# Second attention of a four-layer network on one core: four groups of heads, or one row of 32 steps

### What is the reference?

```python
q = layernorm(x)                      # [8, 112, 512]
Q = q @ Wq.T + bq                     # 16 heads of 32
K = ctx @ Wk.T + bk                   # ctx: [8, 375, 512]
V = ctx @ Wv.T + bv
attn = softmax(Q K^T / sqrt(32))      # per batch and head: [112, 375]
x = x + tanh(g_xattn[1]) * ((attn V) @ Wo.T + bo)
```

### Which lines change?

The four groups become one row of 32 steps (group times batch), written out without loops. A step does the scores of its batch, projects its batch's values, turns its probabilities, projects the output of the step before, projects the keys of the next step's batch, and mixes. The sixth and the eighth step of a group also project one half of the next group's queries. Keys and values go through two PSUM banks that the transposes use as well (4 and 5); the values in SBUF are kept for two steps, no longer for a whole group. On ScalarE all four exponentials of a step come before its four copies. The output bias is added to `x` on GpSimd, no longer on VectorE. Each weight is loaded under a semaphore of its own as soon as its last use in the group is done. The diff follows with most removed lines left out; they stand above.

```diff
         def sb(n, shape):
             return ctx.enter_context(nc.sbuf_tensor(f"l1w_{n}", shape, F32))
...
+        self.q_loaded, self.k_loaded, self.v_loaded, self.o_loaded = s.sems(
+            "l1w", "q_loaded", "k_loaded", "v_loaded", "o_loaded")
         self.q = sb("q", [128, KD, 128])
         self.k = sb("k", [128, KD, 128])
         self.v = sb("v", [128, KD, 128])
         self.o = sb("o", [128, D])
...
+    def load_q(self, sp, d, g):
+        sp.dma_start(self.q[:, :, :], d["l1_w_qT"][g]).then_inc(self.q_loaded, 16)
+    def load_k(self, sp, d, g):
+        sp.dma_start(self.k[:, :, :], d["l1_w_kT"][g]).then_inc(self.k_loaded, 16)
+    def load_v(self, sp, d, g):
+        sp.dma_start(self.v[:, :, :], d["l1_w_vT"][g]).then_inc(self.v_loaded, 16)
+    def load_o(self, sp, d, g):
+        sp.dma_start(self.o[:, :], d["l1_w_oT"][g]).then_inc(self.o_loaded, 16)
     def load_first(self, sp, d):
...
+        self.load_q(sp, d, 0)
+        self.load_k(sp, d, 0)
+        self.load_v(sp, d, 0)
+        self.load_o(sp, d, 0)
 def heads_attention_stage(nc, s, d, w):
...
+    N = NG * B
     VB = 128
     with ExitStack() as ctx:
         def sb(n, shape, dt=F32):
             return ctx.enter_context(nc.sbuf_tensor(f"l1a_{n}", shape, dt))
...
+        (const, o_added, k_done, k_copied, q_done, q_copied, v_done, v_copied, s_done, max_done, shift, e_done,
+         pt_done, pt_copied, z_done, inv_done, z_scaled, y_done, y_added) = s.sems(
+            "l1a", "const", "o_added", "k_done", "k_copied", "q_done", "q_copied", "v_done", "v_copied",
             "s_done", "max_done", "shift", "e_done", "pt_done", "pt_copied", "z_done", "inv_done",
...
+            "z_scaled", "y_done", "y_added")
         b_q = sb("b_q", [128, NG])
         b_k = sb("b_k", [128, NG])
...
         b_v = sb("b_v", [TT, D])
         b_o = sb("b_o", [TOK, D])
         kT = sb("kT", [128, B * T])
...
+        v = sb("v", [TT, 2, KT, VB])
         qT = sb("qT", [128, NT])
         p = sb("p", [TOK, 2, GH, T])
         top = sb("top", [TOK, 2, GH])
         inv = sb("inv", [VB, TOK])
         zT = sb("zT", [VB, 2, TOK])
         block = ctx.enter_context(nc.Block())
...
+        bank_k, bank_v = s.bank[4], s.bank[5]
         z_sum, z_total = s.bank[6][:, 0:TOK], s.bank[6][:, TOK:2 * TOK]
+        def halves(h):
+            return slice(h * HALF, (h + 1) * HALF)
+        def query_of(i):
+            g, b = i // B, i % B
+            if g + 1 < NG and b in (5, 7):
+                return g + 1, (b - 5) // 2
+            return None
         @block.sync
         def _(sp):
             sp.dma_start(b_k[:, :], d["l1_b_k"]).then_inc(const, 16)
             sp.dma_start(b_v[:, :], d["l1_b_v"].partition_broadcast(TT)).then_inc(const, 16)
             sp.dma_start(b_o[:, :], d["l1_b_o"].partition_broadcast(TOK)).then_inc(const, 16)
...
+            for g in range(1, NG):
+                sp.wait_ge(q_done, 2 * g)
+                w.load_q(sp, d, g)
+                sp.wait_ge(k_done, g * B)
+                w.load_k(sp, d, g)
+                sp.wait_ge(v_done, g * B)
+                w.load_v(sp, d, g)
+                sp.wait_ge(y_done, g * B)
+                w.load_o(sp, d, g)
+        @block.gpsimd
+        def _(pool):
+            pool.wait_ge(const, 64)
+            pool.tensor_scalar(b_o[:, :], b_o[:, :], s.tanh_g[0:TOK, 1:2], None, ALU.mult).then_inc(o_added, 1)
+            pool.wait_ge(o_added, 1)
+            for b in range(B):
+                pool.tensor_tensor(s.x[:, b, :], s.x[:, b, :], b_o[:, :], ALU.add).then_inc(o_added, 1)
         @block.tensor
         def _(pe):
...
+            def query(g, h, bank):
+                pe.wait_ge(w.q_loaded, 16 * (g + 1))
+                for k in range(KD):
+                    mm = pe.matmul(bank[:, 0:HALF], w.q[:, k, :], s.xnT[:, k, halves(h)],
+                                   start=(k == 0), stop=(k == KD - 1))
+                mm.then_inc(q_done, 1)
+            def keys(i):
+                g, b = i // B, i % B
+                pe.wait_ge(w.k_loaded, 16 * (g + 1))
+                for k in range(KD):
+                    mm = pe.matmul(bank_k[:, 0:T], w.k[:, k, :], s.ctxT[:, k, b * T:(b + 1) * T],
+                                   start=(k == 0), stop=(k == KD - 1))
+                mm.then_inc(k_done, 1)
+            def values(i):
+                g, b = i // B, i % B
+                pe.wait_ge(w.v_loaded, 16 * (g + 1))
+                for t in range(KT):
+                    for k in range(KD):
+                        mm = pe.matmul(bank_v[0:TT, t * VB:(t + 1) * VB],
+                                       s.ctxT[:, k, b * T + t * TT:b * T + (t + 1) * TT], w.v[:, k, :],
+                                       start=(k == 0), stop=(k == KD - 1))
+                mm.then_inc(v_done, 1)
+            def scores(i):
+                g, b = i // B, i % B
+                pe.wait_ge(k_copied, i + 1)
+                pe.wait_ge(q_copied, 2 * g + 1 + b // (B // 2))
+                if i:
+                    pe.wait_ge(e_done, i * GH)
                 for j in range(GH):
                     r = HD1 * j
                     pe.matmul(s.bank[j][0:TOK, 0:T], qT[r:r + HD1, b * TOK:(b + 1) * TOK],
                               kT[r:r + HD1, b * T:(b + 1) * T], start=True, stop=True).then_inc(s_done, 1)
...
+            def turn(i, j):
+                n = i * GH + j
+                pe.wait_ge(e_done, n + 1)
+                if j == 1:
+                    pe.wait_ge(v_copied, i + 1)
+                if j >= 2:
+                    pe.wait_ge(pt_copied, n - 1)
                 for t in range(KT):
                     mm = pe.transpose(s.bank[4 + n % 2][0:TT, t * TOK:(t + 1) * TOK],
...
+                                      p[:, i % 2, j, t * TT:(t + 1) * TT], s.ident[0:TOK, 0:TOK])
                 mm.then_inc(pt_done, 1)
...
+            def mix(i):
+                pe.wait_ge(pt_copied, (i + 1) * GH)
+                pe.wait_ge(v_copied, i + 1)
+                if i:
+                    pe.wait_ge(z_scaled, i)
                 for t in range(KT):
                     for j in range(GH):
                         r = HD1 * j
...
+                        pe.matmul(z_sum[r:r + HD1, :], v[:, i % 2, t, r:r + HD1], pT[:, i % 2, t, j, :],
                                   start=(t == 0), stop=(t == KT - 1))
                 for t in range(KT):
                     for j in range(GH):
                         r = HD1 * j
...
+                        mm = pe.matmul(z_total[r:r + HD1, :], s.ones[0:TT, 0:HD1], pT[:, i % 2, t, j, :],
                                        start=(t == 0), stop=(t == KT - 1))
                 mm.then_inc(z_done, 1)
...
+            def project(i):
+                pe.wait_ge(w.o_loaded, 16 * (i // B + 1))
+                pe.wait_ge(z_scaled, i + 1)
+                if i:
+                    pe.wait_ge(y_added, i)
+                pe.matmul(s.bank[7][0:TOK, :], zT[:, i % 2, :], w.o[:, :], start=True, stop=True).then_inc(y_done, 1)
+            query(0, 0, s.bank[6])
+            query(0, 1, s.bank[7])
+            keys(0)
+            for i in range(N):
+                scores(i)
+                if i and query_of(i - 1):
+                    g, h = query_of(i - 1)
+                    pe.wait_ge(q_copied, 2 * g + h + 1)
+                values(i)
+                if i == 0:
+                    pe.wait_ge(q_copied, 2)
+                for j in range(GH):
+                    turn(i, j)
+                if i:
+                    project(i - 1)
+                if query_of(i):
+                    pe.wait_ge(pt_copied, i * GH + 4)
+                    query(*query_of(i), bank_v)
+                if i + 1 < N:
+                    pe.wait_ge(pt_copied, i * GH + 3)
+                    keys(i + 1)
+                mix(i)
+            project(N - 1)
         @block.scalar
         def _(act):
             act.wait_ge(const, 64)
...
+            def copy_query(g, h, bank):
+                act.wait_ge(q_done, 2 * g + h + 1)
+                act.activation(qT[:, halves(h)], bank[:, 0:HALF], ACT.Identity, bias=b_q[:, g:g + 1])\
+                   .then_inc(q_copied, 1)
+            def copy_keys(i):
+                g, b = i // B, i % B
+                act.wait_ge(k_done, i + 1)
+                if g:
+                    act.wait_ge(s_done, (i - B + 1) * GH)
+                act.activation(kT[:, b * T:(b + 1) * T], bank_k[:, 0:T], ACT.Identity,
+                               bias=b_k[:, g:g + 1]).then_inc(k_copied, 1)
+            def exponential(i, j):
+                act.wait_ge(shift, 2 * i + j // 2 + 1)
+                if i >= 2:
+                    act.wait_ge(pt_done, (i - 2) * GH + j + 1)
+                act.activation(p[:, i % 2, j, :], s.bank[j][0:TOK, 0:T], ACT.Exp,
+                               bias=low[:, i % 2, j:j + 1], scale=SCALE1).then_inc(e_done, 1)
+            def copy_turned(i, j):
+                n = i * GH + j
```

(141 more changed lines are left out.)

### Where does the old version spend its time?

How to read it: one execution, slowest core, us unless ns; L and a number is a source line. 1 busy time by engine, 2 the same in 40 slices (tenths; PEclk the granted TensorE clock), 3 DMA queues, 4 the chain that set the end, 5 groups by cost and what they waited for, 6 DMA issues and landing times. The chain is left out here.

```text
span 2695.4 us, 35390 instructions
## 1 busy us (share of the span) xinstructions
PE 2415.3 (90%) x10421; PEld 1433.8 (53%) x10422; DVE 999.0 (37%) x2413; ACT 651.3 (24%) x1467; POOL 453.7 (17%) x607
## 2 busy tenths in 40 slices
PE   7899998988888898888889999875999999889888
PEld 4444444454664656656546555442665665345476
DVE  5535344443325234143622223561222222612375
ACT  2444353620111234143201110110111111051221
POOL 6000000003112000000141113316111111700061
PEclk9999999988998998998889999767999999989999
DMA  9101000032772000000516664250444542551220
GB/s 374 57 1 32 24 8 0 0 107 83 246 236 82 20 6 13 17 6 1 156 48 198 201 196 123 83 157 13 145 144 132 160 159 87 160 204 48 82 82 28
DMA packets 151929, 263.96 MB, mean 98 GB/s; under 512 B 16406, under 2 KB 80510, under 8 KB 151325
## 3 DMA queue, kind: packets, MB, share of 16 engines
q1 hardware_dynamic: 117789, 186.08, 21.3%
q0 software_dynamic: 19072, 49.35, 6.5%
q10 hardware_dynamic: 14976, 27.27, 2.7%
HBM read 212.77 MB, written 49.88 MB: 97 GB/s over the span
## 5 line engine op out<-in xcount | busy, mean ns | idle before, releaser
L360 POOL DMA_INDIRECT slot_list<-token_ids,slots x64 | 62.0, 969 | 618.5 <-DVEq L546 599.6
L924 PE MATMUL bank<-f2r_wd,f2b_hT 128*128 (+1 forms) x300 | 137.2, 593 | 1.4 <-DVE f2b_hT L1028 1.4
L250 PE MATMUL bank<-ident,xn 112*128 112x112 f32 x256 | 59.1, 397 | 86.0 <-DVE xn L226 86.0
L905 PE MATMUL bank<-f2r_wg,f2b_xT 128*128 x400 | 128.9, 466 | 1.4 <-ACT f2b_xT L961 1.1
L905 PE MATMUL bank<-f2r_wu,f2b_xT 128*128 x400 | 126.5, 460 | 0.0
L1355 PE MATMUL bank<-l0a_vo,l0a_zT 128*112 128x512 f32 x256 | 115.5, 594 | 2.9 <-DVE l0a_zT L1513 2.9
L1325 PE MATMUL bank<-l_kvcT,xnT 128*112 128x375 f32 x256 | 98.0, 507 | 20.7 <-DVE l0a_qrT L1485 20.7
L360 POOL DMA_INDIRECT slot_list<-token_ids,slots_in x32 | 31.2, 974 | 501.1 <-DVEq L546 492.0
L1416 ACT ACTIVATE l0a_p<-l0a_p,l0a_low 112x375 f32<-112x375 f32 x128 | 77.1, 607 | 114.8 <-DVE l0a_low L1506 113.6
L1015 DVE TENSOR_TENSOR f2b_h<-bank,f2b_acted 128x352 f32<-128x352 f32 x50 | 26.2, 524 | 205.9 <-PE bank L905 205.9
L1496 DVE CUSTOM_DVE_ANT_0 l0a_p<-bank,xn 112x375 f32<-112x375 f32 x128 | 70.3, 549 | 83.2 <-PE bank L1327 83.2
(11 more groups left out here) (375 smaller groups left out, 4551.2 us busy)
## 6 DMA issues: line engine op xcount, KB each, us to landing
slot_rows<-zeros SPq DMA_DIRECT2D x2, 7424.0 KB
slot_rows<-f2b_y ACTq DMA_DIRECT2D x50, 256.0 KB, 3.8
f1r_wg<-in_l_wg SPq DMA_DIRECT2D x16, 704.0 KB, 4.5
f1r_wu<-in_l_wu SPq DMA_DIRECT2D x16, 704.0 KB, 6.2
f2r_wg<-in_l_wg SPq DMA_DIRECT2D x16, 704.0 KB, 4.5
f2r_wu<-in_l_wu SPq DMA_DIRECT2D x16, 704.0 KB, 6.4
xn<-in_l_w_ffn SPq DMA_DIRECT2D x11, 768.0 KB, 4.3
l_raw<-in_l_w_ffn SPq DMA_DIRECT2D x11, 768.0 KB, 4.4
```

Of the source, the lines that this page charges most:

```text
L250: mm = pe.transpose(s.bank[n % 4][:, k * TOK:(k + 1) * TOK], s.xn[:, n, k * 128:(k + 1) * 128], s.ident[0:TOK, 0:TOK])
L360: pool.indirect_dma_start(s.slot_list, bass.IndirectOffsetOnAxis(ap=slots[:, k, b:b + 1], axis=0), s.token_ids[:, b:b + 1], None, **bound) ...
L905: mm = pe.matmul(bank[:, 0:width], xT[:, v, k, :], w[:, bass.ds(at, 1), k, :].rearrange("p o f -> p (o f)"), start=(k == 0), stop=(k == KD ...
L924: mm = pe.matmul(bank_y[v][:, :], hT[0:fn, v, c, :], wd[0:fn, bass.ds(at, 1), c, :].rearrange("p o f -> p (o f)"), start=(c == 0), stop=(c ...
```

### How long did it take before?

| | us |
|---|---|
| median of 3 runs (2694.32 to 2698.57) | 2694.35 |
| the profiled execution's own time | 2697.19 |
| span of the profiled execution | 2695.4 |
| PE (TensorE matmul) busy | 2415.3 (90%) |
| DVE (VectorE) busy | 999.0 (37%) |
| ACT (ScalarE) busy | 651.3 (24%) |

### Did it help?

New time over old: 0.9829, so faster.

The changed kernel takes 2646.93 us (median of 4 runs, 2645.30 to 2649.69) against 2694.34 us before: a ratio of 0.9829, with a 95% interval of 0.9808 to 0.9851. The forecast was 2,648 us.

The account below looks back on a forecast made before the run. TensorE was taken to bound the second attention: 32 x 10.6 = 339 us, plus 28 us queries and about 9 us ends, makes 376 against 423, a gain of 47 us. Predicted 2,648 us, range 2,632 to 2,668.

Parts of the forecast that it names:

- filling and draining: Between the second attention's groups: emptying and filling the row, all on TensorE's path, is what the change removes.
- the ends of the groups: After a group's last scores TensorE needs from 965.84 to 981.14 us to begin the next queries, then waits for first exponentials.
- Not draining between the groups: At group changes: emptying the row, with a 2.54 us wait at the end, lies on TensorE's path and goes.
- The sum: Second attention after the change: 339 us of steps, 28 us of queries, about 9 us at the ends; 376 against 423.
- the start and end: Start and drain of the whole second attention: about 9 us added to the steps and queries.
- The other side: Each step a chain TensorE cannot fill, lowering its clock: 13.4 us a step, about 2,705 us; chance 0.05 slower by over 0.2%.

### Why was the prediction right?

The main cause: TensorE bounds the second attention, and the change gives it projections to do where it used to wait and fall to half clock at the ends of each group's row, and takes out the loop turns there. The same 3328 TensorE instructions of this stage take 373.8 us instead of 421.1, and those 47.3 us are as much as the change in the kernel's time, 2646.93 us against 2694.34. Idle time shrank by 30.3 us and recorded busy time by 17.0 us, with the granted clock up from 0.92 to 0.99.

**TensorE bounds the stage, and filling and draining lie on its path.** Right. With the new order alone, all projections of a group again in front of its steps, the kernel took 2799.03 us and a step 10.29 us, in steps at a granted clock of 0.68. With 5.2 us of values and keys inside it (2.6 + 2.5 by the row sums before), a step takes 10.79 us: that work costs half a microsecond, since it stands in waits, and the granted clock in the steps is 1.00 with it.

**Where the gain is.** The forecast put it at the ends of the groups, not in the middle of the row, and that holds. A batch in the tuned middle took 5.34 us before; with 2.64 us of values and 2.54 us of keys that is 10.52 us, no worse than the new step of 10.79. But a group as a whole took 105.8 us, and now takes 8 x 10.79 + 2 x 3.01 = 92.3 us.

**What the ends consist of.** The forecast lumped three things, which the runs take apart by the length of the stage in their traces:
- Writing the hardware loops out, alone: 421.1 to 406.0 us, and the kernel 2676.84 us. A loop turn kept TensorE waiting for 2.5 us, a wait that the forecast counted without naming the loop, and the queries behind it took 8.0 us instead of 6.2.
- Keeping TensorE busy in the filling with matmuls whose results nothing reads, on top of that: 406.0 to 387.7 us, and the kernel 2666.81 us. This shows that part of the cost was half clock and not waiting: the added work stands in the waits, and the first four batches of the second group shrink from 22.75 to 20.05 us. Its size is the least certain of the three: 18 us for the stage between the two traces, 8 to 10 us between the medians.
- The waits that remained, up to the changed kernel: 387.7 to 373.8 us, 14 us. This is what is left over; no run takes it by itself.

**Not draining between the groups.** Worth less than the word suggests. With the row cut again between the groups, queries and first keys after the last projection, the kernel took 2655.50 us and the stage 380.8 us: 7.0 us for three cuts. The rest of what the loops leave lies with the values and keys inside the steps; no run moved those of a group's first and last steps alone.

**The sum.** 32 steps of 10.6 us, 28 us of queries and 9 us at the ends made 376 us; measured are 373.8. That it came so close is in part luck, since its parts were off and offset each other. The steps took 32 x 10.79 = 345.3 us and not 339, the queries 26.0 us and not 28 (8.0 for the first group, 3.01 for each half of the others), and the start and end, which the forecast put at 9 us without working it out, only 2.5 us. Within a step two terms offset each other as well. Its work is 10.36 us, not 9.8: values take 2.72 us and keys 2.61 us from their first start to the next piece's, where the shares of the row sums were 2.64 and 2.54, and the four transposes 2.05 us where they took 1.59 in the row before (by the program each of the last two waits for a copy on ScalarE). The wait listed is 0.43 us, not 0.8; it stands where the forecast put it, at the value bias and the second exponential.

**The other side.** The forecast's way to a slower kernel, a step as a chain that TensorE cannot fill with a falling clock, is real: it is the kernel at 2799.03 us. In the changed kernel a step holds 10.36 us of work, more than that chain, which is 8.2 us as worked out from durations at full clock and not measured by itself. The forecast's price for this way has a slip: by its own sum 13.4 us a step gives 466 us and about 2,737 us, and 2,705 us goes with 12.4.

In the Trainium skill, "TensorE: Matmul & The Clock Gate", the section "HAM oscillation — how this bites in real kernels" has an engine that waits between bursts start each burst at half clock. The traces agree in the main: after a 3.34 us wait the scores took 1.61 us instead of 0.90, and with matmuls in that wait they took 0.90. In the first group of the kernel before, though, the scores behind a 3.40 us wait took 0.93 us, and only the transposes after them were slow.

### What carries over to other kernels?

Where TensorE bounds a stage, look at the ends of its pipelined rows before their middle, and count an idle piece there for itself and, where the granted clock fell behind it, for the slower work that follows. Projections that depend on nothing in the row are the best filler; moving them into the steps paid for a longer chain that alone would have made the kernel 4% slower. Before giving loops or draining the credit, write the loops out alone and cut the row alone: here they gave 15 and 7 of 47 us of the stage.

### What did the runs show of the hardware?

A turn of the hardware loop cost TensorE 2.54 us before the next group's first query matmul (2.6 us at most, 7.6 us in three turns), although its weights had been loaded some 50 us before; with the loops written out the queries follow at once. In the Trainium skill, "Runtime: NRT & Kernel Launch", the section "Instruction fetch mechanics" says that a taken branch out of the fetched window makes the engine fetch before it goes on; the wait agrees with that. In the trace before, one packet of the DMA queue for instructions moves in each of the three turns, within 0.1 us of the end of the last output projection. The trace does not say for which engine, and with the loops written out such a packet near the second turn goes with no wait, so the fetch as the cause is not shown.

Short waits that recur went with full clock: 0.62 us in every 5.34 us of the old row's middle, and 0.43 us in every 10.79 us, each at a granted clock of 1.00 with scores of 0.90 us. 2.12 us in a step of 10.29 us, beside shorter waits, went with a mean granted clock of 0.68 over the eight steps of a group.
